# Gate and up products in f16 with y in two scaled parts, and a convolution that streams both parts of u at once

**Profile.** How to read it: one execution, slowest core, us unless ns; L and a number is a source line. 1 busy time by engine, 2 the same in 40 slices (tenths; PEclk the granted TensorE clock), 3 DMA queues, 4 the chain that set the end, 5 groups by cost and what they waited for, 6 DMA issues and landing times.

```text
span 80.4 us, 1940 instructions; the slowest of 8 cores (80.1 to 80.7 us)
## 1 busy us (share of the span) xinstructions
PE 70.7 (88%) x715; PEld 63.8 (79%) x715; DVE 58.0 (72%) x190; ACT 31.9 (40%) x83; POOL 30.7 (38%) x61
## 2 busy tenths in 40 slices
PE   5997699909999998999999997799999999999720
PEld 5996699809999996999999986586877989988510
DVE  0499854798899799825988989835658859965760
ACT  0600042391312903269593260565415243247420
POOL 5199320093748936085540422476006024000000
PEclk9999999996599999999999999999999999999999
DMA  0979999999999999999999967999998300000042
GB/s 5 261 112 259 335 290 340 338 336 324 316 339 345 348 315 345 299 342 350 324 333 335 313 211 131 180 218 273 388 404 346 151 4 8 0 0 0 0 181 80
DMA packets 5497, 19.06 MB, mean 237 GB/s; under 512 B 1256, under 2 KB 1648, under 8 KB 5360
## 3 DMA queue, kind: packets, MB, share of 16 engines
q0 software_dynamic: 2448, 12.91, 50.6%
q1 hardware_dynamic: 2320, 5.20, 23.1%
q10 hardware_dynamic: 720, 0.83, 4.2%
HBM read 16.28 MB, written 0.57 MB: 210 GB/s over the span
## 4 chain that ended last, share of the span: by engine, by line
PE 34%; DVE 32%; DMA 9%; ACT 9%; issue 9%; POOL 2%; ACTq 1%; DVEq 0%; POOLq 0%
PE acc L991 10%; DMA x_in<-x_mix 9%; PE ps_gate L1045 4%; PE ps_up L1045 4%; DVE x_in L615 4%; PE acc L1059 3%; PE ps_misc L1059 3%; DVE w_q L829 3%; POOL ffn_weights L375 2%; ACT w_exp L520 2%; PE acc L968 2%; PE ps_gate L977 2%; DVE w_raw L828 2%; PE ps_misc L968 2%; DVE w_exp L822 2%
## 5 line engine op out<-in xcount | busy, mean ns | idle before, releaser
L375 POOL TENSOR_TENSOR ffn_weights<-x_in,ffn_weights 128x256 fp32r<-128x256 f32 x13 | 11.1, 852 | 17.0 <-ACT ffn_weights L481 17.0
L991 PE MATMUL acc<-ffn_weights 128*128 128x512 f32 x56 | 16.0, 408 | 1.3 <-POOL ffn_weights L375 1.2
L991 PEld LDWEIGHTS acc<-ffn_weights 128*128 128x128 f32 x56 | 9.7, 193 | 3.3 <-issue 2.2
L977 PEld LDWEIGHTS ps_gate<-y_hi,ffn_weights 128*128 128x128 f32 x56 | 8.9, 197 | 3.5 <-DMA ffn_weights<-weights 2.1
L481 ACT ACTIVATE ffn_weights<-x_in 128x256 fp32r<-128x256 f32 x14 | 5.8, 413 | 14.4 <-DVE x_in L615 14.4
L977 PE MATMUL ps_gate<-y_hi,ffn_weights 128*128 128x256 f32 x56 | 9.7, 295 | 1.9 <-DMA ffn_weights<-weights 1.9
L615 DVE SCALAR_TENSOR_TENSOR x_in<-ps_up,param,x_in 128x256 f32<-128x256 f32 x14 | 6.7, 480 | 5.3 <-ACT x_in L477 5.3
L977 PE MATMUL ps_up<-y_hi,ffn_weights 128*128 128x256 f32 x56 | 9.8, 299 | 0.0
L977 PE MATMUL ps_up<-y_lo,ffn_weights 128*128 128x256 f32 x56 | 9.2, 289 | 0.0
L977 PE MATMUL ps_gate<-y_lo,ffn_weights 128*128 128x256 f32 x56 | 9.0, 283 | 0.0
L977 PEld LDWEIGHTS ps_up<-y_hi,ffn_weights 128*128 128x128 f32 x56 | 8.0, 198 | 0.6 <-DVE x_in L615 0.4
(11 more groups left out here) (176 smaller groups left out, 124.9 us busy)
## 6 DMA issues: line engine op xcount, KB each, us to landing
ffn_weights<-weights POOLq DMA_DIRECT2D x13, 768.0 KB, 12.4
toep<-conv_kernel_padded SPq DMA_DIRECT2D x8, 256.5 KB, 5.8
toep<-toep SPq DMA_DIRECT2D x8, 256.0 KB, 3.9
w_raw<-w POOLq DMA_DIRECT2D x1, 1024.0 KB, 11.9
late_in<-late POOLq DMA_DIRECT2D x1, 832.0 KB, 10.5
x_in<-x_mix SPq DMA_DIRECT2D x2, 256.0 KB, 4.9
x_in<-x_mix ACTq DMA_DIRECT2D x2, 256.0 KB, 7.5
ffn_weights<-weights POOLq DMA_DIRECT2D x1, 512.0 KB, 7.7
```

The lines of the kernel that those rows point to most:

```text
L375: nc.gpsimd.tensor_tensor(h_lo[:, j, :], act_h[:, j % HBUFS, :], h_hi[:, j, :].bitcast(F32), ALU.subtract).then_inc(s_hlo, 1)
L977: last = M(ps[:, 0:ROWS], w[:, j, k, :], (y_hi, y_lo)[part][:, k, :], start=(part == 0 and k == 0), stop=(part == 1 and k == KT - 1))
L991: last = M(acc[tt][:, :], h[:, j, tile_cols(tt)], down_w[:, j, :], start=(j == 0 and part == 0), stop=(j == NJ - 1 and part == 1))
```

**Starting point.**

| | us |
|---|---|
| median of 3 runs | 82.66 (82.53 to 82.83) |
| the profiled execution, its own time | 82.98 |
| its span in the profile (slowest core; cores 80.1 to 80.7) | 80.7 |
| TensorE matmuls busy | 70.7 |
| VectorE busy | 58.0 |
| ScalarE busy | 31.9 |
| GpSimd busy | 30.7 |

**Computes.**

```python
# block 0: a 32x32 matrix per batch entry over the channels, then a gated FFN over the 512 columns
y = einsum('bct,bcd->bdt', x, L0_cond_weights[itok_B_0_15])
gate_out = y @ (gate_t * gate_s[:, None]).T            # 1792 hidden values
up_out = y @ (up_t * up_s[:, None]).T
hidden = silu(gate_out) * up_out
x = x + hidden @ (down_t * down_s[:, None]).T
# block 1: a causal convolution over the columns, a skip term and a mask, then a product in e4m3
K = 2.0 * einsum('hn,hnl->hl', Ct, exp(P)).real        # from log_dt, C, log_A_real, A_imag
z = (causal_conv(x, K) + x * D[:, None]) * mask
q_out = quantize_fp8(dequantized(quantize_fp8(z)) @ dequantized(quantize_fp8(w)).T)
x = x + q_out * output_scale
```

**Change tried.** The gate and up weights are loaded into an f16 tile of their own, in nine transfers of one or two hidden tiles, and the down weights into an f32r tile, in seven transfers of two. The hidden parts get tiles of their own. y is written as two f16 parts: a bound on y is formed from sums of squares of x and of the mixing weights (ScalarE squares with accumulation, TensorE adds them over the partitions), VectorE makes a power of two from it, ScalarE scales y by it into the high part, and VectorE forms the low part; the gate and up scales are multiplied by the inverse. The mix writes its columns in the order of the rows, each value twice.

In the convolution the leading kernel part meets both parts of u in one matmul, whose two results lie side by side in a PSUM bank, and the kernel's rest meets the high part of u: two matmuls for each channel and shift. ScalarE copies the half of the low part out of PSUM, and VectorE adds it to the other half before the multiplication that was there.

The convolution kernel's matmuls and its side work move from hidden tile 7 to 8, and four down products of the second row tile move into the loop, at hidden tiles 8 to 11. The host passes the down weights apart from the gate and up weights.

```diff
--- before.py
+++ after.py
...
 PARTS = 2
-PART_PAIRS = [(0, 0), (0, 1), (1, 0)]
 HS = 4
...
 DOWN_LAG = 2
+UP_LOADS = [(0, 1), (1, 2), (2, 4), (4, 6), (6, 8), (8, 10), (10, 12), (12, 13), (13, 14)]
+Y_MIN, Y_MAX = 2.0 ** -80, 2.0 ** 100
+Y_SCALE_BITS = 202.0 * 2 ** 23
+INVERSE_BITS = 254.0 * 2 ** 23
 HBUFS = DOWN_LAG + 1
...
-        w_all = sb("ffn_weights", [P, NJ, 3, 512], F32R)
-        gate_w, up_w = (w_all[:, :, n, :].rearrange("p j (k f) -> p j k f", k=KT) for n in range(2))
-        down_w = w_all[:, :, 2, :]
-        h_hi, h_lo = (w_all[:, :, 0, n * ROWS:(n + 1) * ROWS] for n in range(2))
+        up_all = sb("gate_up_weights", [P, NJ, 2, 512], F16)
+        gate_w, up_w = (up_all[:, :, n, :].rearrange("p j (k f) -> p j k f", k=KT) for n in range(2))
+        down_w = sb("down_weights", [P, NJ, 512], F32R)
+        h_hi, h_lo = (sb(n, [P, NJ, ROWS], F32R) for n in ("hidden_high", "hidden_low"))
         const = sb("const", [P, sum(CONST_COLS.values())])
...
         param = sb("param", [P, sum(PARAM_COLS.values())])
-        ssm_par, skip, gate_sc, up_sc, scale_in = (param[:, columns(PARAM_COLS, n)] for n in PARAM_COLS)
+        ssm_par, skip, gate_in, up_in, scale_in = (param[:, columns(PARAM_COLS, n)] for n in PARAM_COLS)
+        gate_up_in = param[:, columns(PARAM_COLS, "gate_s").start:columns(PARAM_COLS, "up_s").stop]
         par = ssm_par.rearrange("p (a h) -> p a h", a=5)
...
-        y_hi = sb("y_hi", [P, KT, ROWS], F32R)
-        y_lo = sb("y_lo", [P, KT, ROWS], F32R)
+        y_hi = sb("y_hi", [P, KT, ROWS], F16)
+        y_lo = sb("y_lo", [P, KT, ROWS], F16)
+        x_square, w_square = sb("x_square", [P, G]), sb("w_square", [P, 1])
+        y_bound, y_half, y_scale, y_unscale = (sb(n, [P, 1]) for n in ("y_bound", "y_half", "y_scale", "y_unscale"))
+        ffn_scales = sb("ffn_scales", [P, 2 * NJ])
...
         x1 = sb("x1", [P, TILES, T])
+        squares = x1[:, :, :].rearrange("p a t -> p (a t)").bitcast(BF16).rearrange("p (g t) -> p g t", g=G)
         abs_x = sb("abs_x", [P, T], BF16)
...
-        def groups_of(ps):
-
-            return ps[:, :].rearrange("p (g n) -> p g n", g=G)[:, :, 0:MIX_COLS].rearrange("p g (q b) -> p g q b", b=GB)
-
-        def rows_of_groups(y, k):
-            return y[:, k, :].rearrange("p (q g b) -> p g q b", g=G, b=GB)
-
+        def mixed(ps, g):
+
+            return ps[:, :].rearrange("p (z q g b) -> p g z q b", z=2, q=H, g=G)[:, g, :, :, :]
...
-        LOADED_AHEAD = 8
-
         WARM_START, WARM_CONV = 61, 12
-        BOUND_AT, KERNEL_AT = 4, 7
-        DOWN_BETWEEN, TURN_AT = 6, 12
+        BOUND_AT, KERNEL_AT = 4, 8
+        LAST_IN_LOOP = range(8, 12)
+        DOWN_BETWEEN, TURN_AT = 8, 12
...
         def _(pool):
-            def load_weights(j):
-
-                pool.dma_start(w_all[:, j, :, :], weights[j, :, :, :]).then_inc(s_w[j], 16)
+            def load_gate_up(n):
+                first, end = UP_LOADS[n]
+                pool.dma_start(up_all[:, first:end, :, :].rearrange("p j n f -> p j (n f)"),
+                               weights[first:end, :, :].rearrange("j p f -> p j f")).then_inc(s_w[n], 16)
+
+            def load_down(n):
+                pool.dma_start(down_w[:, 2 * n:2 * n + 2, :].rearrange("p j f -> p (j f)"), down[n, :, :]).then_inc(s_wd[n], 16)
...
-            pool.dma_start(w_all[:, 0, 0:2, :], weights[0, :, 0:2, :]).then_inc(s_w[0], 16)
-            for j in range(1, LOADED_AHEAD):
-                load_weights(j)
-                if j == 1:
-                    pool.dma_start(w_all[:, 0, 2, :], weights[0, :, 2, :]).then_inc(s_wd, 16)
+            for n in range(5):
+                load_gate_up(n)
+                if n > 0:
+                    load_down(n - 1)
+
             def load_w1():
...
-            ahead = [lambda j=j: load_weights(j) for j in range(LOADED_AHEAD, NJ)]
-            loads = {0: (ahead[0],), 1: (load_w1,), 2: (ahead[1],), 3: (ahead[2],), 4: (ahead[3],), 5: (ahead[4],), 6: (ahead[5],),
+            loads = {0: (lambda: load_gate_up(5),), 1: (load_w1,), 2: (lambda: load_down(4),), 3: (lambda: load_gate_up(6),),
+                     4: (lambda: load_down(5),), 5: (lambda: load_gate_up(7),), 6: (lambda: load_gate_up(8), lambda: load_down(6)),
                      7: (load_late,)}
...
                     act.wait_ge(s_hlo, j - HBUFS + 1)
-                A(act_h[:, j % HBUFS, :], pg[j % 2][:, 0:ROWS], ACT.Silu, scale=gate_sc[:, j:j + 1]).then_inc(s_silu, 1)
+                A(act_h[:, j % HBUFS, :], pg[j % 2][:, 0:ROWS], ACT.Silu, scale=ffn_scales[:, j:j + 1]).then_inc(s_silu, 1)
...
             A(skip_abs[:, 0:1], half_pi[:, :], ACT.Silu)
+            act.wait_ge(s_cw, 16)
+            A(abs_xr[:, 0, 0:H * COND], cond_in[:, 0:H * COND], ACT.Square, accum_out=w_square[:, :]).then_inc(s_sq, 1)
+            for g in range(G):
+                act.wait_ge(s_x[g], 16)
+                A(squares[:, g, :], x_in[:, g, :], ACT.Square, accum_out=x_square[:, g:g + 1]).then_inc(s_sq, 1)
+            act.wait_ge(s_ysc, 1)
             for k in range(KT):
                 act.wait_ge(s_mix, k + 1)
-                A(rows_of_groups(y_hi, k), groups_of(mix_banks[k]), ACT.Copy).then_inc(s_yhi, 1)
-
-            work_before = {7: (kernel_out,)}
-            work_before.update({8 + m: (lambda m=m: w1_rounders(m),) for m in range(KT)})
+                A(y_hi[:, k, :], mix_banks[k][:, 0:ROWS], ACT.Copy, scale=y_scale[:, :]).then_inc(s_yhi, 1)
+
+            work_before = {8 + m: (lambda m=m: w1_rounders(m),) for m in range(KT)}
+            work_before[KERNEL_AT] = (kernel_out,) + work_before[KERNEL_AT]
             side_work = {0: (ssm_half_angle, ssm_turns), 3: (channel_bound, ssm_trig), 6: (lambda: w1_scaled(0, 1),),
...
             act.wait_ge(s_par, 16)
+            act.wait_ge(s_fsc, 1)
             for j in range(NJ):
...
+            def conv_low(tt, n):
+                act.wait_ge(s_conv, 2 * tt + n + 1)
+                act.wait_ge(s_wq, KT)
+                A(halves(low, tt)[n], by_rows(conv_banks[2 * tt + n][:, HS * KT * B:]), ACT.Copy).then_inc(s_low, 1)
+
             def row_powers(tt):
...
                     magnitudes(tt, n)
+                if tt:
+                    conv_low(0, 0)
                 for n in range(2):
...
                 row_powers(tt)
+            conv_low(0, 1)
...
-            for tt in range(TILES):
-                for n in range(2):
-                    coarse_small(tt, n)
+            for n in range(2):
+                coarse_small(0, n)
+            conv_low(TILES - 1, 0)
+            conv_low(TILES - 1, 1)
+            for n in range(2):
+                coarse_small(TILES - 1, n)
             for n in range(2):
...
                 dve.wait_ge(s_silu, j + 1)
-                V.scalar_tensor_tensor(act_h[:, j % HBUFS, :], pu[j % 2][:, 0:ROWS], up_sc[:, j:j + 1], act_h[:, j % HBUFS, :],
+                V.scalar_tensor_tensor(act_h[:, j % HBUFS, :], pu[j % 2][:, 0:ROWS], ffn_scales[:, NJ + j:NJ + j + 1], act_h[:, j % HBUFS, :],
                                        ALU.mult, ALU.mult).then_inc(s_h, 1)
...
+            def y_scales():
+
+                dve.wait_ge(s_ybd, 1)
+                step(V.tensor_scalar(y_bound[:, :], pg[1][:, 0:1], Y_MIN, Y_MAX, ALU.max, ALU.min))
+                step(V.tensor_scalar(y_half[:, :].bitcast(I32), y_bound[:, :].bitcast(I32), -0.5, Y_SCALE_BITS, ALU.mult, ALU.add))
+                V.tensor_scalar(y_scale[:, :].bitcast(I32), y_half[:, :].bitcast(I32), EXP_MASK, None, ALU.bitwise_and).then_inc(s_ysc, 1)
+                dve.wait_ge(s_ysc, 1)
+                step(V.tensor_scalar(y_unscale[:, :].bitcast(I32), y_scale[:, :].bitcast(I32), -1.0, INVERSE_BITS, ALU.mult, ALU.add))
+                V.tensor_scalar(ffn_scales[:, :], gate_up_in, y_unscale[:, :], None, ALU.mult).then_inc(s_fsc, 1)
+                dve.wait_ge(s_fsc, 1)
+
             def mixed_low():
...
                     dve.wait_ge(s_yhi, k + 1)
-                    V.tensor_tensor(rows_of_groups(y_lo, k), groups_of(mix_banks[k]),
-                                    rows_of_groups(y_hi, k).bitcast(F32), ALU.subtract).then_inc(s_ylo, 1)
+                    V.scalar_tensor_tensor(y_lo[:, k, :], mix_banks[k][:, 0:ROWS], y_scale[:, :],
+                                           y_hi[:, k, :], ALU.mult, ALU.subtract).then_inc(s_ylo, 1)
...
                 dve.wait_ge(s_conv, 2 * tt + n + 1)
-                return mark(V.tensor_tensor(halves(z, tt)[n], by_rows(conv_banks[2 * tt + n][:, 0:HS * KT * B]),
-                                            halves(unscale_m, tt)[n], ALU.mult))
+                dve.wait_ge(s_low, 2 * tt + n + 1)
+                high = by_rows(conv_banks[2 * tt + n][:, 0:HS * KT * B])
+                step(V.tensor_tensor(halves(z, tt)[n], high, halves(low, tt)[n], ALU.add))
+                return mark(V.tensor_tensor(halves(z, tt)[n], halves(z, tt)[n], halves(unscale_m, tt)[n], ALU.mult))
...
             ssm_rates()
+            y_scales()
```

(64 more changed lines are left out.)

**Forecast.** The prediction took VectorE's nearly full chain to lead the loop, with TensorE full for most of it. Its terms, +1.1 +0.7 -1.0 -0.5 +0.7, summed to +1.0, giving 83.6 us, range 81.3 to 85.0.

**After the run.** New time over old: 1.0447, so slower.

| | before | after |
|---|---|---|
| median, us | 82.75 (4 runs, 82.53 to 83.11) | 86.52 (4 runs, 86.21 to 86.70) |
| ratio to before | 1 | 1.0447 (95% interval 1.0394 to 1.0501) |
| profiled execution: time, span | 82.98, 80.7 | 86.34, 84.5 |

A forecast was written before the change was run, and what follows sets the result against it.

The forecast's parts named there:

- TensorE's work is not what bounds the loop; VectorE's chain is: Loop over 14 hidden tiles: VectorE, busy 6.24 of 7.00 us, leads, so little of f16's 1.7 us TensorE saving counts.
- The start costs +1.1 us: Before y's first evacuation: sums of squares, a bound, three dependent VectorE steps and the scaling add 1.1 us.
- VectorE's full chain carries a late start to the end: From the start through the loop: VectorE's side work runs almost without a gap, so the start's +1.1 us is carried on.
- The convolution kernel's work one hidden tile later costs +0.7: In the loop: 64 small matmuls move one tile later, and with them VectorE's split ahead of the last weights: +0.7 us.
- The moved down products and the f16 gain give back 1.0: Behind the loop: moving the last tile's down products into the loop, with the f16 gain, saves some 1.0 us.
- The convolution gives 0.5 and costs 0.7: After the loop: 64 matmuls for 96 save at most 1.1 us per tile, 0.5 counted; ScalarE copies and VectorE passes cost 0.7.

**Why the prediction had the right direction and a quarter of the size.**

The prediction was 83.6 us, 0.9 above the time before; measured were 86.52, 3.8 above it. The main cause of the measured loss, 82.75 to 86.52 us, is the new work between the mix and the first gate matmul. Without the bound, with a constant scale in its place, the changed kernel took 84.02 us: the bound costs 2.5 of the 3.8 us (2.3 by the ratios to the kernel before). It does so in two ways. The first evacuation of y began at 12.77 us instead of 10.79, because it now waits for the whole mix, the last bound matmul (behind it on TensorE) and three dependent VectorE steps. And TensorE was idle for 1.3 us meanwhile; on five of eight cores its granted clock then fell to 0.50, the 1.2 GHz level, and on the slowest core twelve of the sixteen matmuls of the first hidden tile ran at half speed. With 20 matmuls that fill the idle time the clock stayed at 1.00 on all cores in this stretch and the kernel took 85.51 us, so the clock is about 1.0 of the 2.5 us (0.7 of the 2.3 by the ratios).

The parts add up to the loss. By the ratios, taken out of the changed kernel the bound gives back 2.3 us, the later place of the convolution kernel's work 0.4 and the moved down products 0.3 (within the noise); put alone into the kernel before, f16 with a constant scale costs 0.8 and the convolution -0.2 (within the noise). Together that is 3.6 of 3.7 us.

Point by point:

- **TensorE's work is not what bounds the loop; VectorE's chain is.** Right. The f16 matmuls take 0.60 us for four instead of 0.63, as forecast, and with f16 weights and parts of y and a constant scale alone the kernel took 83.40 us, 1.0% slower than before. The Trainium skill, "TensorE: Matmul & The Clock Gate", section "Back-to-back issue gap", gives N/2.4 + 2.5 ns as the gap of isolated matmuls of N columns at the full clock, by which 256 columns make an estimate of 109 ns. The trace, a stream of weight loads and matmuls, comes out at the same figure for f16: groups of four start about 0.44 us apart.
- **The start costs +1.1 us.** This step failed: it cost 3.3 us at VectorE's first multiplication (14.09 to 17.38 us). Three things were missed or sized too small. The old evacuation did not begin straight behind the mix, as the prediction read it, but some 0.6 us before the mix's end (10.79 to 11.43 us), as soon as its own bank was done; the new one waits for all banks, the bound and VectorE's steps: +1.98 us at its start. An evacuation to f16 with a scale is slower (0.84 us for two instead of 0.66): +0.35 us until the fourth is done. And the clock: from the end of the evacuations to the multiplication it took 3.04 us for 2.08, +0.96. These three make the 3.29. On the three cores that kept the full clock the last stretch took 1.9 us, so that the half clock itself cost 1.1 us on the slowest core, of a stretch that was else 0.2 shorter than before.
- **VectorE's full chain carries a late start to the end.** Right, and the reason why the mis-sized term counted in full: the delay was 3.29 us at the first and 3.49 at the sixth multiplication, and taking the bound away brought both forward by 2.9.
- **The convolution kernel's work one hidden tile later costs +0.7.** The mechanism was right and the size close: with that work put back, the stretch from the sixth multiplication to the first second rounding of the last weights shrank from 8.91 to 8.34 us, its length before, and the kernel took 85.77 us, 0.4 (by the ratios) to 0.75 us less.
- **The moved down products and the f16 gain give back 1.0.** This step failed: they gave nothing. With the down products put back behind the loop the kernel took 86.27 us for 86.52, a difference within the noise, and f16 alone was a loss, as said above. Row tile 0's accumulator ends with the last hidden tile's low part, which VectorE makes; with the products moved, TensorE waited 0.83 us for it.
- **The convolution gives 0.5 and costs 0.7.** Right in its mechanism and nearly in size: the new convolution alone made 82.70 us, a ratio of 0.9981 (0.9948 to 1.0014), where +0.2 us had been forecast. Its trace shows 0.5 us gained up to the last low part of u and 0.6 lost from there to the last row tile's last product (0.8 to the last addition), through VectorE's wait of 0.48 us for ScalarE's copy and one more pass on each half.

So the sum should have read about +3.3 +0.6 +0.0 -0.5 +0.8 = +4.2 on the slowest core of the profile, where the last addition came 4.34 us later (another 0.2 us came in between the first and the sixth multiplication); the median of the runs rose by 3.8.

**What to carry to other kernels.**

Where an evacuation starts bank by bank behind the matmuls, a scale that depends on all the data turns the overlap into a barrier: count the overlap that is lost, the steps of the bound, and what TensorE does while it waits. Ask of each delay ahead of a chain that is already full (here VectorE's) whether anything later can absorb it; if nothing waits for another engine for long, it arrives at the end in full. And a saving on an engine that waits for another at the end of the stage, as the moved products and the f16 matmuls here, should be counted as zero until a row shows that the other engine has slack.

**What the runs showed of the hardware.**

The kernel before has the same dip on two of its cores, and it costs nothing there. On core 1 TensorE was nearly idle from 16 to 18 us (busy for 0.09 us), behind VectorE's longest stretch of side work. Stretches of that core, each with its length, the busy times of PE, PEld, DVE, ACT and POOL, the granted clock, the DMA share and GB/s:

```profile
17.00:18.00 1.00, 0.04 (x1) 0.04 (x1) 0.90 (x5) 0.97 (x3) 0.92 (x4) 1.00 0.95 301
...
20.00:21.00 1.00, 1.00 (x6) 1.00 (x6) 0.90 (x5) 0.78 (x2) 0.47 (x1) 0.50 1.05 279
```

The clock is at 0.50 at 20 us, but VectorE is as busy as before (0.90), its second multiplication by up comes 5.12 us after the first (14.39 to 19.51), on core 7 with the full clock 5.11, and core 1's span is 80.4 us among 80.1 to 80.7. So in this kernel the half clock cost time where VectorE waited for TensorE (2.35 us before its first multiplication in the kernel after), and none where it did not.
